# One-hot rows split between ScalarE and VectorE, and the last two jobs' stages closer together

**Profile.** The page is one execution under the profiler, slowest core; times in us unless marked ns, Lnnn a source line. Parts: engine busy times, 40 slices in busy tenths (PEclk is TensorE's granted clock), DMA queues, the critical chain, the costliest instruction groups (busy, mean ns, idle before and its releaser), DMA issues.

```text
span 1320.4 us, 17698 instructions
## 1 busy us (share of the span) xinstructions
PE 1006.6 (76%) x5052; PEld 663.8 (50%) x5052; DVE 954.0 (72%) x3322; ACT 397.5 (30%) x1543; POOL 879.5 (67%) x900
## 2 busy tenths in 40 slices
PE   6147887864478898778888898888887788779777
PEld 3133465632355565555555565555654465555454
DVE  7554787289777778887777778877767787688431
ACT  6462361111232332223323332133321333223121
POOL 5476777577777777777777777667775777777000
PEclk9579988977788998999889998789968899788977
DMA  7886577665666666666666666656665666666110
GB/s 169 215 240 179 157 198 195 181 177 151 180 182 176 180 180 179 177 192 179 189 186 179 178 171 176 166 164 184 174 169 147 167 174 181 189 187 170 53 32 17
DMA packets 128232, 222.58 MB, mean 169 GB/s; under 512 B 26058, under 2 KB 86371, under 8 KB 128132
## 3 DMA queue, kind: packets, MB, share of 16 engines
q0 software_dynamic: 54752, 152.23, 41.9%
q1 hardware_dynamic: 73236, 69.18, 18.7%
q10 hardware_dynamic: 144, 0.01, 0.0%
HBM read 188.52 MB, written 32.82 MB: 168 GB/s over the span
## 4 chain that ended last, share of the span: by engine, by line
DVE 38%; PE 30%; issue 10%; ACT 9%; DMA 8%; POOL 4%; SPq 1%; DVEq 0%; ACTq 0%; POOLq 0%
DVE hot L1108 9%; PE bank L1490 9%; ACT region L779 6%; DVE found L1093 4%; PE bank L1602 4%; POOL gath L618 3%; DVE match L1092 3%; PE bank L1442 2%; DVE match L1091 2%; DMA xn_in<-table 2%; PE bank L1594 2%; DMA region<-base_dram 2%; PE bank L1541 2%; DMA agg_dram<-s_out 2%; PE bank L1469 2%
## 5 line engine op out<-in xcount | busy, mean ns | idle before, releaser
L638 POOL DMA_INDIRECT gath<-table,cols x831 | 815.3, 981 | 299.5 <-issue 241.0
L1490 PE MATMUL bank<-gath,hot 128*64 128x256 f32 x1898 | 292.4, 460 | 177.0 <-DVE hot L1108 176.8
L1490 PEld LDWEIGHTS bank<-gath,hot 128*64 128x64 f32 x1898 | 149.5, 162 | 294.5 <-DVE hot L1108 201.8
L1108 DVE TENSOR_SCALAR hot<-iota_w,rel,wall 128x64 f32<-128x64 f32 x949 | 228.5, 342 | 4.5 <-DVE wall L1096 0.3
L779 ACT ACTIVATE region<-bank,head 125x32 f32<-125x32 f32 x400 | 110.5, 342 | 16.3 <-DVE head L1191 16.3
L1093 DVE TENSOR_REDUCE found<-match 128x14 f32<-128x686 f32 (+1 forms) x119 | 103.2, 867 | 4.1
L779 ACT ACTIVATION_READ_ACCUMULATOR region<-bank,head 125x1 f32 x400 | 98.5, 262 | 0.0
L832 ACT ACTIVATE region<-bank,sb_s 128x250 f32<-128x250 f32 x24 | 11.3, 469 | 284.8 <-PE bank L1659 256.6
L1617 PE MATMUL bank<-region 128*128 128x250 f32 x400 | 96.3, 383 | 0.0
L1442 PE MATMUL bank<-ident,region 125*128 125x125 f32 x400 | 68.9, 306 | 16.7 <-issue 8.8
L1617 PEld LDWEIGHTS bank<-region 128*128 128x128 f32 x400 | 73.3, 192 | 15.6 <-issue 8.4
(11 more groups left out here) (251 smaller groups left out, 1702.7 us busy)
## 6 DMA issues: line engine op xcount, KB each, us to landing
gath<-table,cols POOLq DMA_INDIRECT x831
agg_dram<-s_out SPq DMA_DIRECT2D x119, 64.0 KB
xn_in<-table SPq DMA_DIRECT2D x25, 250.0 KB
region<-in_x_dram SPq DMA_DIRECT2D x25, 250.0 KB
region<-agg_dram SPq DMA_DIRECT2D x25, 250.0 KB
base_dram<-region SPq DMA_DIRECT2D x25, 250.0 KB
region<-base_dram SPq DMA_DIRECT2D x25, 250.0 KB
out_dram<-region SPq DMA_DIRECT2D x25, 250.0 KB
```

Of the source, the lines that this page charges most:

```text
L638: pool.indirect_dma_start(gath[:, BT * par + i], None, table[0:N, :], bass.IndirectOffsetOnAxis(ap=cols[:, b, i:i + 1], axis=0)).then_inc( ...
L1108: return V.tensor_scalar(hot[:, k % 4, i], iota64, rel[:, b, c:c + 1], w, ALU.is_equal, ALU.mult)
L1490: last = M(bank[par][WINDOW * h:WINDOW * h + WINDOW, 0:D], hot[:, k % 4, i], gath[:, slot, 0:D], start=(s == (1 if b == h == 0 else 0)), s ...
```

**Starting point.**

| what | before |
| --- | --- |
| median of 3 runs | 1330.25 us (1329.16 to 1332.39) |
| the profiled execution | 1322.08 us, span 1320.4 us |
| PE (TensorE matmul) busy | 1006.6 us, 76% |
| DVE (VectorE) busy | 954.0 us, 72% |
| POOL (GpSimd) busy | 879.5 us, 67% |
| ACT (ScalarE) busy | 397.5 us, 30% |
| granted TensorE clock, mean | 0.868 |

**Computes.**

```python
xn = layernorm(x)
# neighbour sums, both directions of every edge, weight alpha[type]
w = alpha[edge_type]
s = xn @ W
g = segment_sum(w * s[dst], src) + segment_sum(w * s[src], dst) + bias
# linear attention: softmax of q over features, of k over nodes
m = layernorm_gamma((softmax(q) * scale) @ (softmax(k).T @ v) @ Wout)
x = x + g + m
z = layernorm(x)
out = x + shared_mlp(z) + sum(top-2 of 4 gated experts of z)
```

**Change tried.** ScalarE writes the unweighted one-hots: `relu(1 - abs(iota - rel))`, with `rel` now stored negated, eight `Abs` activations of 64 columns and one `Relu` of the whole half, with a semaphore `a_hot` to VectorE. ScalarE does so for half k at step 4k - 6, where VectorE works on that half at step 4k - 4. VectorE multiplies all eight by their weights in one operation, after it has put the neighbouring weights into columns 0 and BT + 1 of `wall`. Offsets of stages are now by job: job 22 takes its output from 42 to 33 steps behind its start, jobs 23 and 24 have all stages in 22 steps where it was 47. Starts of the last two jobs, the verdict, the copying of the sums to SBUF and their storing move by some steps.

```diff
-    AT_Y, AT_MOMENTS, AT_ZN, AT_ZT, AT_LOG, AT_EA, AT_EB, AT_L2 = 5, 7, 11, 14, 16, 17, 20, 24
-    AT_GA, AT_GB, AT_GC, AT_GT, AT_SPREAD, AT_GATED, AT_OUT, AT_RES, AT_STORE = 17, 20, 22, 27, 29, 31, 42, 43, 46
+    STAGES = ("turn_agg", "y", "moments", "zn", "zt", "log", "ea", "eb", "l2", "ga", "gb", "gc", "gt", "spread",
+              "gated", "out", "res", "store")
+    FAR = dict(zip(STAGES, (0, 5, 7, 11, 14, 16, 17, 20, 24, 17, 20, 22, 27, 29, 31, 42, 43, 46)))
+    NEAR = dict(zip(STAGES, (0, 2, 4, 6, 8, 9, 9, 10, 13, 10, 12, 14, 15, 16, 17, 19, 20, 21)))
+    MID = dict(FAR, out=33, res=34, store=37)
...
+    def at(job, stage):
+        if not isinstance(job, int) or not LASTJOB - 3 < job <= LASTJOB:
+            return FAR[stage]
+        return (NEAR if job > LASTJOB - 2 else MID)[stage]
...
-        at = max(at, summed((needed(n) - 1) // 2) + 8)
+        next_at = max(next_at, summed((needed(n) - 1) // 2) + (8 if n < PAIRS - 2 else 4))
...
-    VERDICT = MLP_AT[-2] + 30
+    VERDICT = MLP_AT[-1] + 13
...
-    STORE_AT = {summed(b) + 3: b for b in range(BODIES)}
-    SUM_AT = {summed(b) + 2: b for b in range(BODIES)}
+    STORE_AT = {summed(b) + 1: b for b in range(BODIES)}
+    SUM_AT = {summed(b) + 1: b for b in range(BODIES)}
...
+            def one_hot(k):
+
+                b, hf = k // 2, k % 2
+                cols_ = list(range(2, 2 * LT + 1, 2)) + [0] if b == BODIES - 1 else list(range(STEPS * hf, STEPS * hf + STEPS))
+                if k >= 4:
+                    act.wait_ge(g_mm, 4 * (k - 3))
+                for i, c in enumerate(cols_):
+                    act.activation(hot[:, k % 4, i], iota_w[:, 0:WINDOW], ACT.Abs, bias=rel[:, b, c:c + 1]).then_inc(a_dist, 1)
+                act.wait_ge(a_dist, STEPS * k + len(cols_))
+                h = hot[:, k % 4, 0:len(cols_)]
+                act.activation(h, h, ACT.Relu, bias=ones[:, 0:1], scale=-1.0).then_inc(a_hot, 1)
...
             for step in range(END):
+                if step % 4 == 2 and 2 <= (step + 6) // 4 < 2 * BODIES - 1:
+                    one_hot((step + 6) // 4)
                 beside(step)
...
-                if k >= 4:
-                    dve.wait_ge(g_mm, 4 * (k - 3))
-
-                def row_hot(i, c):
...
-                    return V.tensor_scalar(hot[:, k % 4, i], iota64, rel[:, b, c:c + 1], w, ALU.is_equal, ALU.mult)
-                wide = list(range(2, 2 * LT + 1, 2)) + [0] if last else list(range(STEPS * hf, STEPS * hf + STEPS))
-                for i, c in enumerate(wide):
-                    if b or c:
-                        ins = row_hot(i, c)
-                ins.then_inc(g_hot, 1)
...
+                if hf == 1:
+                    t.mark(V.tensor_copy(wall[:, b, BT + 1:BT + 2], wall[:, b, BT:BT + 1]))
+                    do(V.tensor_copy(wall[:, b + 1, 0:1], wall[:, b, BT - 1:BT]))
+                h = hot[:, k % 4]
+                dve.wait_ge(a_hot, k + 1)
+
+                def rows_hot(to, sl, count):
+                    return V.tensor_tensor(to, to, wall[:, b, sl].unsqueeze(2).to_broadcast([P, count, WINDOW]), ALU.mult)
...
+                    rows_hot(h, slice(STEPS * hf, STEPS * hf + STEPS), STEPS).then_inc(g_hot, 1)
...
-                if isinstance(job, int) and job == LASTJOB - 1:
-                    pe.wait_ge(z_got, 1)
```

More of the change, by code:

```diff
@@ L50, in program @@
     PAIRS = UNITS // 2
+    LASTJOB = PAIRS - 1
     U2 = 2 * U
@@ L99, in program @@
     SAME_AT = {EXP0 - 2 + (5 * k) // 3: k for k in range(1, HALO)}
-    AT_Y, AT_MOMENTS, AT_ZN, AT_ZT, AT_LOG, AT_EA, AT_EB, AT_L2 = 5, 7, 11, 14, 16, 17, 20, 24
-    AT_GA, AT_GB, AT_GC, AT_GT, AT_SPREAD, AT_GATED, AT_OUT, AT_RES, AT_STORE = 17, 20, 22, 27, 29, 31, 42, 43, 46
-    SPAN = AT_STORE + 1
+    STAGES = ("turn_agg", "y", "moments", "zn", "zt", "log", "ea", "eb", "l2", "ga", "gb", "gc", "gt", "spread",
[3 more added lines that the diff above has]
+    MID = dict(FAR, out=33, res=34, store=37)
+    SPAN = FAR["store"] + 1
+    def at(job, stage):
+        if not isinstance(job, int) or not LASTJOB - 3 < job <= LASTJOB:
+            return FAR[stage]
+        return (NEAR if job > LASTJOB - 2 else MID)[stage]
     AT_SCALE, AT_QT, AT_MIX = 6, 13, 23
     LEAD = AT_MIX - 6
-    AT_LN, AT_BASE = LEAD + AT_MOMENTS, LEAD + 11
+    AT_LN, AT_BASE = LEAD + FAR["moments"], LEAD + 11
     AT_X, AT_BST = LEAD - 1, LEAD + 15
@@ L120, in needed, with earlier @@
         return min(NG, int((U2 * (n + 1) + SLACK) / RATE) + 1)
-    MLP_AT, at = [], P2_AT[-1] + 31
+    MLP_AT, next_at = [], P2_AT[-1] + 31
     for n in range(PAIRS):
-        at = max(at, summed((needed(n) - 1) // 2) + 8)
[L125 to L128, removed]
-    VERDICT = MLP_AT[-2] + 30
-    P3_AT = [t_ - LEAD for t_ in [MLP_AT[0] - EVERY] + MLP_AT[:-1]]
+        next_at = max(next_at, summed((needed(n) - 1) // 2) + (8 if n < PAIRS - 2 else 4))
+        next_at = -(-next_at // 4) * 4
+        MLP_AT.append(next_at)
+        next_at += EVERY if n < PAIRS - 2 else 12
+    VERDICT = MLP_AT[-1] + 13
+    P3_AT = [MLP_AT[0] - EVERY - LEAD] + [t_ - LEAD - FAR["moments"] + at(n, "moments")
+                                          for n, t_ in enumerate(MLP_AT[:-1])]
     END = MLP_AT[-1] + SPAN + 1
-    STORE_AT = {summed(b) + 3: b for b in range(BODIES)}
-    SUM_AT = {summed(b) + 2: b for b in range(BODIES)}
-    def earlier(off, step, n):
-        return sum((t_ + off, m) < (step, n) for m, t_ in enumerate(MLP_AT[:-1]))
+    STORE_AT = {summed(b) + 1: b for b in range(BODIES)}
+    SUM_AT = {summed(b) + 1: b for b in range(BODIES)}
+    def earlier(stage, step, n):
+        return sum((t_ + at(m, stage), m) < (step, n) for m, t_ in enumerate(MLP_AT[:-1]))
     def mixed(step):
@@ L378, in program @@
         f_ra = sem("f_relu1a")
+        a_dist, a_hot = sem("hot_distance"), sem("hot_unweighted")
         f_gl, f_ge, f_p, f_pe, f_g, f_gt, f_gtc, f_gb, f_2, f_h2, f_e2, f_e2g, f_o, f_res, f_st = (sem(n) for n in (
@@ L555, in beside @@
                 for n, o in due(step + 4, MLP_AT, SPAN + 3):
-                    if o == 0:
+                    if o == (0 if n < PAIRS - 2 else 2):
                         sp.wait_ge(g_st, 16 * needed(n))
                         load_agg(n, n)
-                    if o == 7:
+                    if o == (3 if n == PAIRS - 2 else 7):
                         sp.wait_ge(q_st, 16 * (n + 1))
                         load_rows(n, n)
-                    if o == AT_STORE + 4:
+                    if o == at(n, "store") + 4:
                         store_out(n, n)
@@ L711, in _, with by_tile @@
                 norm(u)
-            def by_tile(to, o, b0, tiles, j0):
+            def by_tile(to, o, b0, tiles, j0, sign):
                 v = bank[b0][:, 0:tiles * GC].rearrange("p (j b h) -> p j b h", j=tiles, h=2)
@@ L717, in by_tile @@
                 for h in range(2):
-                    last = act.copy(w[:, :, :, 1 - h], v[:, :, :, h])
+                    last = act.activation(w[:, :, :, 1 - h], v[:, :, :, h], ACT.Copy, scale=sign)
                 last.then_inc(t_ca, 1)
@@ L721, in _ @@
                 act.wait_ge(t_turn, n + 2)
-                by_tile(to, o, b0, 4, 0)
-                by_tile(to, o, b0 + 1, 3, 4)
+                by_tile(to, o, b0, 4, 0, -1.0 if to is rel else 1.0)
+                by_tile(to, o, b0 + 1, 3, 4, -1.0 if to is rel else 1.0)
             edge = bank[7][:, 0:GC].rearrange("p (b h) -> p b h", h=2)
-            act.copy(rel[:, :, BT + 1], edge[:, :, 0])
-            act.copy(rel[:, 1:BODIES, 0], edge[:, 0:BODIES - 1, 1]).then_inc(t_ca, 1)
+            act.activation(rel[:, :, BT + 1], edge[:, :, 0], ACT.Copy, scale=-1.0)
+            act.activation(rel[:, 1:BODIES, 0], edge[:, 0:BODIES - 1, 1], ACT.Copy, scale=-1.0).then_inc(t_ca, 1)
             def copy_turned(n):
@@ L846, in mixture @@
                     copy_agg(job)
-                if o == AT_ZN:
+                if o == at(job, "zn"):
                     normalize(job, par)
-                if o == AT_ZT + 1:
+                if o == at(job, "zt") + (1 if at(job, "zt") > 8 else 0):
                     copy_z(job)
-                if o == AT_EA + 2:
+                if o == at(job, "ea") + (2 if at(job, "zt") > 8 else 0):
                     relu1(job, 0)
-                if o == AT_EB + 1:
+                if o == at(job, "eb") + (1 if at(job, "zt") > 8 else 0):
                     relu1(job, 1)
-                if o == AT_GA + 3:
+                if o == at(job, "ga") + (3 if at(job, "zt") > 8 else 0):
                     gate_exp(job)
-                if o == AT_L2 + 1:
+                if o == at(job, "l2") + (1 if at(job, "zt") > 8 else 0):
                     relu2(job)
-                if o == AT_GB + 3:
+                if o == at(job, "gb") + (3 if at(job, "zt") > 8 else 0):
                     gate_exp2(job)
-                if o == AT_GT + 1:
+                if o == at(job, "gt") + (1 if at(job, "zt") > 8 else 0):
                     copy_weights(job)
```

(68 more changed lines are left out.)

**Predicted.** GpSimd's gathers were taken to pace the main part, limiting gains there to about 52 us. From 1330 us, 20 us off the gather phase and 20 us off the end gave 1290 us, 1268 to 1312 in 8 of 10 cases.

**Outcome.** The edit cost 0.87% of the run time.

The changed kernel takes 1343.67 us (median of 12 runs, 1333.71 to 1347.4) where the kernel before takes 1332.24 us (median of 12, 1324.18 to 1346.71): 1.0087 times as long, 95% interval 1.0057 to 1.0118. It is slower by 0.9%, against the forecast. The profiled execution of after took 1346.81 us (span 1345.1 us), near the top of its runs, and that of before 1322.08 us, near the bottom of its own, so the two traces lie about 25 us apart where the medians differ by 11.4 us.

A forecast was written before the change was run, and what follows sets the result against it.

The forecast's parts named there:

- GpSimd's gathers pace the main part, and the ring wait bounds what can be gained there: Gather phase: GpSimd, not VectorE, sets the pace; its 52.3 us waiting for freed rows caps gains at about 52 us.
- VectorE's half gets shorter by about 1 us, which shortens TensorE's waits, 20 us: Gather phase: one-hots about 1 us earlier per half cut TensorE's and some of GpSimd's waits, giving 20 of 52 us.
- ScalarE has room, and its work is off the path while a half ahead suffices: ScalarE over 119 halves: 360 us added to its 397.5 us of 1320 fits and stays off the path.
- The strongest way to slower: ScalarE's queue: one-hots behind its waits for TensorE lose 0.3 us per half, 36 us, ending at 1346 us; slower overall 0.07.
- The last jobs closer together save 20 us: End of kernel: moving the job before the last and an earlier output forward removes perhaps 20 us of interleaving.

**Why the prediction was wrong.**

The forecast was 1290 us from a start of 1330: 20 us from the gather phase and 20 us from the end. Measured was 1343.67 us, 0.87% slower than before.

**The main cause.** The one-hots were put into ScalarE's queue ahead of small operations that other engines wait for, and ScalarE works its queue in order. VectorE's wait for one of these, the first exponential of the gates, grew from 96.3 to 175.2 us over the run, and the weights and one-hots of the next half stand behind that wait in VectorE's program. TensorE's wait for another, the copy of the turned gate weights, grew from 1.0 to 30.2 us, while its wait for one-hots fell only from 176.8 to 164.7. So TensorE's sums come later, the ring of gathered rows is freed later, and GpSimd waits 75.8 us for it instead of 52.3. The Trainium skill, PSUM — Partial Sum Buffer, section Engine vs sequencer instructions, says that the queues of ScalarE, VectorE and GpSimd are strict first in, first out; the traces agree: the exponential of a job whose input was ready at 721.2 us ran at 729.98, behind 9 us of other work.

With the one-hot split alone the kernel was slower by 1.11%. With ScalarE's distance operations left out (one wide operation per half stays, and the one-hots hold other values), the changed kernel fell from 1343.67 to 1293.32 us. With only the exponential moved two steps earlier on ScalarE, past the one-hot and two other groups of work, it fell to 1304.88 us, VectorE's wait for it to 51.8 us and the ring wait to 22.3 us. Without that move, adding the split to the packed last jobs cost 16.9 us (1326.80 to 1343.67); with it, the two were level (1306.58 and 1304.88), to about 1%.

In all seven kernels TensorE's waits for VectorE's one-hots and for the copy of the gate weights, added over the run, stand in the same order as the traced times:

| kernel | both waits, us | profiled execution, us |
| --- | --- | --- |
| the change without ScalarE's distance operations | 150.8 | 1294.66 |
| the change with the exponential earlier | 159.1 | 1304.62 |
| packed last jobs with the exponential earlier | 165.5 | 1308.61 |
| packed last jobs alone | 176.6 | 1321.42 |
| before | 177.8 | 1322.08 |
| the split alone | 190.2 | 1342.84 |
| the whole change | 194.9 | 1346.81 |

Two things stay open. The exponential passed three groups, so the share of the one-hot alone in those 38.8 us (1343.67 to 1304.88) is not shown; and no run parts the late exponential from the late copy.

**"GpSimd's gathers pace the main part, and the ring wait bounds what can be gained there": right.** Gathers took 981 ns before and 988 after, and the gather phase moved by what the ring wait moved: 23.5 us more waiting, last gather 23.1 us later. With the exponential moved, the ring wait fell by 53.5 us from the changed kernel, and the last gather came 38.8 us earlier; most of the difference went into gathers that took longer (7.0 us in all) and more of the pauses between them (9.6 us). No run gained more than the ring's 52.3 us there.

**"VectorE's half gets shorter by about 1 us, which shortens TensorE's waits, 20 us": right by itself, and used up by ScalarE.** The sizes held: eight operations gave way to one of 689 ns, and VectorE's busy time fell by 128 us. With the same relief of VectorE and ScalarE's distance operations left out, the kernel took 1293.32 us, where the packed last jobs with VectorE's own one-hots took 1326.80, and TensorE waited 149.0 us for one-hots instead of 175.5. In the changed kernel the freed time went into waiting for ScalarE's exponential. That wait stood on the page of before with 96.3 us and had no term in the sum. It was a limit without the split too: moving the exponential while VectorE kept its one-hots gave 1306.58 us.

**"ScalarE has room, and its work is off the path while a half ahead suffices", so a price of nothing: this step failed.** The room was there (704.2 us busy of 1345), and the one-hots came in time (19.0 us of waiting for them). The path still got longer, since other operations in the same queue came late. The distance operations cost the changed kernel 50 us (1343.67 against 1293.32), which took back all that the rest of the change gave. The total of an engine's busy time was taken for the delay of each operation.

**The strongest way to slower** was named as one-hots queueing behind ScalarE's waits, 0.3 us per half, ending at 1346 us. The engine was right, but the mechanism ran the other way: other work queued behind the one-hots. That the time came near is luck.

**"The last jobs closer together save 20 us": right in sign, too large.** The packed stages alone gave a ratio of 0.9942 (0.9907 to 0.9978), 6 to 8 us. In that kernel's trace the time from the end of the wait for the last sums to the end of the span fell from 61.4 to 57.7 us. In the changed kernel's trace it was 62.2 us: TensorE's idle time for the last sums' trip did go, from 8.78 to 2.42 us, but the outputs of the two jobs before stand ahead of the last job's stages in TensorE's order, and at a lower clock they took 8.0 and 8.3 us where an output took 4.4 us shortly before. Multiplied, the two parts give 1.0111 x 0.9942 = 1.0052, somewhat under the whole's 1.0087 and within what the intervals of the parts allow.

**What to carry to other kernels.**

Before work is moved to an engine with free time, list which engine waits for what in that engine's queue, and put the new work behind those operations, not ahead of them: one small operation that another engine waits for can cost more than the engine's mean load suggests. Before an engine is relieved, look at what ended its own idle time in that stage; if it waits, move the thing it waits for first. Here one exponential issued two steps earlier was worth 39 us with the rewritten one-hots, and without them 20 us by the medians and 26 by the ratios.

**What the runs showed of the hardware.**

Gathers got longer by a little wherever VectorE multiplied wide: 979, 981 and 982 ns mean in the three kernels with VectorE's one-hots, 988, 992, 996 and 997 ns in the four with the 512-wide multiply; 6 to 18 ns over 831 gathers is 5 to 15 us. In the changed kernel's timeline most gathers take 0.95 us. Those at 903.91 and 908.93 us, which overlap VectorE's operations on two tensors in SBUF (an addition at 904.68 us, a wide multiply at 908.54), take 1.15 and 1.12 us; but one at 906.42 us, beside a product of two tensors in SBUF, takes 0.95. The Trainium skill, GPSIMD Engine Reference, section Specifications, says that GpSimd's interfaces to SBUF are shared with VectorE and contend with VectorE operations that have two SBUF inputs; the means agree in direction, the single gathers only in part, and no run here isolates it.

TensorE's last stages ran at half pace. In the changed kernel the two-matmul group of an output (128x256) took 0.43 us at 1229.78 us and 0.85 us at 1287.83, with an idle 2.42 us shortly before; the mean granted clock was 0.61 from 1300 us to the end, near the lower of its two levels (1.2 of 2.4 GHz). From the end of the wait for the last sums to the end of the span it was 0.64, where in the kernel before it was 0.75.
